# Pre-norm attention block and feed-forward block, 32 sequences on one core: first group by sequences, transposes behind the projections, one product for the shared block

### What does this kernel compute?

```python
# x: (32, 256, 128); 16 heads of 64; layer norm without scale and shift
h = silu(x @ W1.T + b1) @ W2.T + b2          # DIM 128 -> 128 -> 128
qkv = h @ Wg.T + bg                          # 128 -> 3072
q, k, v = split(qkv) into 16 heads of 64
dots = q @ k.T * 64 ** -0.5                  # per head, 256 x 256
dots = where(j >= i + 64, -inf, dots)        # the causal mask, 64 later keys allowed
out = softmax(dots) @ v                      # heads joined
attn = out @ Wo.T + bo
x = x + attn(layernorm(x))
x = x + gelu(layernorm(x) @ w1 + b1) @ w2 + b2   # hidden 512
```

### Which lines change?

- The first group's layers up to the first k and q run on each sequence's 256 columns by themselves, with semaphores of their own, in banks of their own, and ScalarE writes high parts while VectorE writes low parts. x of the first group is loaded in two halves. The query scale of the first pair is folded into the splitting.
- The key, query and value weights are loaded in pieces, into the x tile's last six groups instead of the work tile (those groups of x are loaded after the weights are split), and are split in pieces by GpSimd and ScalarE before and during units 0 to 6 of group 0. The first two v projections move into unit 0.
- In every unit both sequences' transposes come after the key and query projections. ScalarE's, VectorE's and GpSimd's orders follow: the copy of the values (ScalarE) goes ahead of k and q, and the copies of the transposed probabilities go behind them; the first reciprocal goes ahead of k and q.
- The two 64x64 copies of the block that both heads share become one multiplication by a mask of ones and zeros over 128 partitions, which also writes the zeros.
- The matmuls that fill TensorE's waits in the prologue are 128 columns wide instead of 512, on a tile of zeros, and begin before x has landed.

```diff
+RAW_GROUP = GROUPS - 6
...
-        w_raw = work[:, 0:W_O]
+        w12_raw = work[:, 0:W_G]
+        w_raw = x_all[:, RAW_GROUP * GROUP:]
...
+        FIRST_TX_PS, FIRST_M1_PS, FIRST_M2_PS = (ring[1], ring[0]), bank[2:4], bank[0:2]
+        FIRST_K_PS, FIRST_Q_PS = (pv_ps, ring[0]), (o_ps, ring[1])
+        FIRST_V_PS = (pv_ps, o_ps)
+
+
+        QK_PIECES = ((1, 2), (2, 4), (4, PAIRS))
+
+        def qk_of(t, m, first, end):
+
+            return t[:, m * HEADS * HEAD_DIM + first * P:m * HEADS * HEAD_DIM + end * P]
+
+        def seq(b):
+
+            return slice(b * SEQ, (b + 1) * SEQ)
+
+
+        WARM_BEGIN = 11
...
-            load_x(0, 1, x_in)
-            sp.dma_start(w_raw[:, W_1:W_1 + P], w1t).then_inc(w12_in, 16)
-            sp.dma_start(w_raw[:, W_2:W_2 + P], w2t).then_inc(w12_in, 16)
+            for b in range(2):
+                sp.dma_start(x_all[:, seq(b)].rearrange("p (n d) -> p n d", d=DIM),
+                             x_v[:, 2 * b:2 * b + 2, :]).then_inc((x_in, x_half_in)[b], 16)
+            sp.dma_start(w12_raw[:, W_1:W_1 + P], w1t).then_inc(w12_in, 16)
+            sp.dma_start(w12_raw[:, W_2:W_2 + P], w2t).then_inc(w12_in, 16)
             sp.dma_start(bias[:, :], biases).then_inc(bias_in, 16)
-            sp.dma_start(w_raw[:, W_G:W_O], wgt).then_inc(wg_in, 16)
+            for m in range(2):
+                sp.dma_start(qk_of(w_raw, m, 0, 1), qk_of(wgt, m, 0, 1)).then_inc(w_first_in, 16)
+            sp.dma_start(w_raw[:, W_V - W_G:W_V - W_G + 512], wgt[:, W_V - W_G:W_V - W_G + 512]).then_inc(wv_in, 16)
+            for m in range(2):
+                sp.dma_start(qk_of(w_raw, m, 1, PAIRS), qk_of(wgt, m, 1, PAIRS)).then_inc(wqk_in, 16)
+            sp.dma_start(w_raw[:, W_V - W_G + 512:], wgt[:, W_V - W_G + 512:]).then_inc(wv_half_in, 16)
             load_x(1, 2, x_1_in)
             sp.dma_start(late_raw[:, 0:W_F1 - W_O], wot).then_inc(wof_in, 16)
             sp.dma_start(late_raw[:, W_F1 - W_O:W_F2 - W_O], fw1).then_inc(wof_in, 16)
             sp.dma_start(late_raw[:, W_F2 - W_O:N_W - W_O], fw2).then_inc(wof_in, 16)
-            load_x(2, GROUPS, x_rest_in)
+            load_x(2, RAW_GROUP, x_rest_in)
+            sp.wait_ge(w_first_ready, 1)
+            sp.wait_ge(wqk_ready, len(QK_PIECES))
+            sp.wait_ge(wv_ready, 2)
+            load_x(RAW_GROUP, GROUPS, x_tail_in)
...
+                normalise(n * 2, 2 * u)
+                if first and u == 0:
+                    wv_low(1)
+                if first and u == 1:
+                    pool.wait_ge(wof_in, 48)
+                    hi_part(w_hi[:, W_O:W_F1], late_raw[:, 0:W_F1 - W_O], wo_hi_ready)
+                if u == MOMENTS_AT:
+                    inverse_deviations(it + 1, mv_ready, rstd_step, rstd_ready)
+                if u == F_MOMENTS_AT and last:
+                    inverse_deviations(0, f_mv, f_rstd_step, f_rstd)
+                if not (first and u < 2):
+                    values_parts(n - 2, (u - 2) % PAIRS)
+                normalise(n * 2 + 1, 2 * u + 1)
+                if first and u == 0:
+                    wqk_low(2)
+                if first and u == 1:
+                    pool.wait_ge(wo_hi_ready, 1)
+                    lo_part(w_lo[:, W_O:W_F1], late_raw[:, 0:W_F1 - W_O], w_hi[:, W_O:W_F1]).then_inc(wo_ready, 1)
+                if first and u == 3:
+                    hi_part(w_hi[:, W_F1:N_W], late_raw[:, W_F1 - W_O:], wf_hi_ready)
+                if first and u in (4, 6):
+                    cols = slice(*((W_F1, W_F2) if u == 4 else (W_F2, N_W)))
+                    pool.wait_ge(wf_hi_ready, 1)
+                    lo_part(w_lo[:, cols], late_raw[:, cols.start - W_O:cols.stop - W_O], w_hi[:, cols]).then_inc(wf_ready, 1)
...
-            for n, (a, b) in enumerate(((W_G, W_V), (W_V, W_O))):
-                pool.wait_ge(wg_hi_ready, n + 1)
-                pool.tensor_tensor(w_lo[:, a:b], w_raw[:, a:b], w_hi[:, a:b].bitcast(F32),
-                                   ALU.subtract).then_inc(wg_ready, 1)
-
-            pool.wait_ge(wg_ready, 2)
-            pool.wait_ge(w12_ready, 1)
-            for b in range(2):
-                pool.memset(probs_t[HEAD_DIM:P, b, 0, PT_FROM:P], 0.0)
-                last = pool.memset(probs_t[0:HEAD_DIM, b, 1, PT_FROM:P], 0.0)
-            last.then_inc(zeros_ready, 1)
-            pool.wait_ge(zeros_ready, 1)
...
+            pool.wait_ge(wv_in, 16)
+            hi_part(w_hi[:, W_V:W_V + 512], w_raw[:, W_V - W_G:W_V - W_G + 512], wv_hi_ready)
+            pool.wait_ge(s_ready, 1)
+            pool.wait_ge(wqk_in, 32)
+            wq_scale(1, 2)
+            wv_low(0)
             swap_h(0)
-
-            pool.wait_ge(wof_in, 48)
-            pool.tensor_scalar(w_hi[:, W_O:N_W], late_raw[:, :], 1.0, 1.0, ALU.mult,
-                               ALU.mult).then_inc(wof_hi_ready, 1)
-            pool.wait_ge(wof_hi_ready, 1)
-            pool.tensor_tensor(w_lo[:, W_O:N_W], late_raw[:, :], w_hi[:, W_O:N_W].bitcast(F32),
-                               ALU.subtract).then_inc(wof_ready, 1)
+            wqk_low(0)
+            wq_scale(2, PAIRS)
+            wqk_low(1)
             group(0, first=True)
...
-                if not (first and u == 0):
-                    before, p = pair_before(it, u, 1)
-                    transposes(before, 2 * p, True)
+                before, p = pair_before(it, u, 1)
+                if first and u in (0, 1, 3):
+                    pe.wait_ge(wqk_ready, (1, 2, None, 3)[u])
                 if not (last and u == PAIRS - 1):
                     run(("k", *pair_after(it, u)))
                     run(("q", *pair_after(it, u)))
                 if not (first and u == 0):
-                    transposes(before, 2 * p + 1, True)
+                    for b in range(2):
+                        transposes(before, 2 * p + b, True)
+                if first and u == 0:
+                    pe.wait_ge(wv_ready, 1)
+                    for i in range(2):
+                        do(("v", it, i), FIRST_V_PS[i])
+                if first and u == 1:
+                    pe.wait_ge(wv_ready, 2)
                 if first and u == 3:
-                    pe.wait_ge(wof_ready, 1)
+                    pe.wait_ge(wo_ready, 1)
...
+                    pe.matmul(o_ps[:, 0:P], y[:, 0:P], y[:, 0:P], start=True, stop=True)
+
+            def first_high(ps, w, a, hi_own, b):
+
+                pe.wait_ge(hi_own, 1)
+                pe.matmul(ps[:, seq(b)], w[0], a[0][:, seq(b)], start=True, stop=False)
+                pe.matmul(ps[:, seq(b)], w[1], a[0][:, seq(b)], start=False, stop=False)
+
+            def first_low(ps, w, a, own, done, b):
+
+                pe.wait_ge(own, 1)
+                pe.matmul(ps[:, seq(b)], w[0], a[1][:, seq(b)], start=False, stop=True).then_inc(done, 1)
...
+            pe.wait_ge(zeros_ready, 1)
+            keep_warm(WARM_BEGIN)
+            pe.wait_ge(consts_ready, 1)
+            first_transposes(0, xn_first, tx_first)
+            keep_warm(1)
             pe.wait_ge(w12_ready, 1)
-            do(("m1", 0, 0))
-            keep_warm(WARM[2])
-            do(("m2", 0, 0))
-            keep_warm(WARM[3])
-            pe.wait_ge(wg_ready, 1)
-            do(("k", 0, 0), FIRST_K_PS)
-            do(("q", 0, 0))
-            pe.wait_ge(wg_ready, 2)
-            do(("v", 0, 0))
-            do(("v", 0, 1), FIRST_V1_PS)
+            xnt, s_parts, h_parts = (xnt_hi, xnt_lo), (s_hi, s_lo), (h_hi, h_lo)
+            first_high(FIRST_M1_PS[0], w_parts(W_1), xnt, xnt_hi_first, 0)
+            first_transposes(1, xn_ready, tx_done)
+            first_low(FIRST_M1_PS[0], w_parts(W_1), xnt, xnt_first, m1_first, 0)
+            keep_warm(2)
+            first_high(FIRST_M1_PS[1], w_parts(W_1), xnt, xnt_hi_ready, 1)
+            first_low(FIRST_M1_PS[1], w_parts(W_1), xnt, xnt_ready, m1_done, 1)
+            keep_warm(4)
+            first_high(FIRST_M2_PS[0], w_parts(W_2), s_parts, s_hi_first, 0)
+            keep_warm(1)
+            first_low(FIRST_M2_PS[0], w_parts(W_2), s_parts, s_first, m2_first, 0)
+            keep_warm(1)
+            first_high(FIRST_M2_PS[1], w_parts(W_2), s_parts, s_hi_ready, 1)
+            keep_warm(1)
+            first_low(FIRST_M2_PS[1], w_parts(W_2), s_parts, s_ready, m2_done, 1)
+            keep_warm(1)
+            pe.wait_ge(w_first_ready, 1)
+            for b, (hi_own, own, k_own, q_own) in enumerate(((h_hi_first, h_first, k_first, q_first),
+                                                             (h_hi_ready, h_ready, k_done, q_done))):
+                products = ((FIRST_K_PS[b], W_G + HEADS * HEAD_DIM, k_own), (FIRST_Q_PS[b], W_G, q_own))
+                for ps, at, _ in products:
+                    first_high(ps, w_parts(at), h_parts, hi_own, b)
+                for ps, at, done in products:
+                    first_low(ps, w_parts(at), h_parts, own, done, b)
...
-                if not (first and u == 0):
-                    probs_t_out(n * 2 - 2, 0)
```

(117 more changed lines are left out.)

160 lines of the change are left out of this document (104 added, 56 removed).

### What does the profiler show before the change?

The page is one execution under the profiler, slowest core; times in us unless marked ns, Lnnn a source line. Parts: engine busy times, 40 slices in busy tenths (PEclk is TensorE's granted clock), DMA queues, the critical chain, the costliest instruction groups (busy, mean ns, idle before and its releaser), DMA issues.

```text
span 1190.7 us, 33073 instructions
## 1 busy us (share of the span) xinstructions
PE 1161.0 (98%) x9588; PEld 936.8 (79%) x9588; DVE 962.9 (81%) x3878; ACT 1028.5 (86%) x3030; POOL 836.4 (70%) x1463
## 2 busy tenths in 40 slices
PE   6899999999999999999999999999999999988998
PEld 3788888888888888888888888888788888766776
DVE  4788888888888888888888888888888888857996
ACT  3889989998989998998989998989899898876886
POOL 6577777677677768777777767776877777764653
PEclk8999999999999999999999999999999999998999
DMA  7000000000000000000000000000000000000111
GB/s 234 2 2 2 2 0 0 0 0 0 0 0 0 0 0 0 0 0 0 0 0 0 0 0 0 0 0 0 0 0 0 0 0 2 2 1 9 45 35 54
DMA packets 12354, 11.57 MB, mean 10 GB/s; under 512 B 544, under 2 KB 10016, under 8 KB 12192
## 3 DMA queue, kind: packets, MB, share of 16 engines
q1 hardware_dynamic: 12320, 11.16, 3.1%
HBM read 6.96 MB, written 4.19 MB: 9 GB/s over the span
## 4 chain that ended last, share of the span: by engine, by line
PE 84%; DVE 9%; ACT 3%; issue 2%; POOL 1%; DVEq 0%; POOLq 0%; ACTq 0%
PE bank L535 17%; PE bank L503 16%; PE bank L517 14%; PE bank L176 11%; PE bank L178 10%; PE bank L177 10%; DVE xn L858 2%; PE bank L514 2%; DVE o_lo L840 1%; ACT k_hi L671 1%; DVE k_lo L841 1%; DVE q_lo L841 1%; PE bank L472 1%; DVE stats L846 1%; DVE x_all L1000 1%
## 5 line engine op out<-in xcount | busy, mean ns | idle before, releaser
L326 POOL TENSOR_SCALAR work<-work,inv_sum 128x192 f32<-128x192 f32 (+1 forms) x1024 | 450.5, 466 | 256.3 <-DVE inv_sum L879 254.6
L680 ACT ACTIVATE work<-work,row_min 128x192 f32<-128x192 f32 (+1 forms) x1024 | 482.0, 474 | 35.2 <-DVE row_min L870 32.3
L870 DVE CUSTOM_DVE_ANT_0 work<-bank,mask 128x192 f32<-128x192 f32 (+1 forms) x1024 | 333.3, 386 | 41.4 <-PE bank L503 36.4
L517 PE MATMUL bank<-ident,work 128*128 128x128 f32 x1536 | 244.1, 277 | 1.6 <-DVE row_min L870 1.6
L517 PEld LDWEIGHTS bank<-ident,work 128*128 128x128 f32 x1536 | 181.1, 140 | 54.1 <-issue 19.9
L535 PE MATMUL bank<-work,v 128*64 128x256 f32 (+1 forms) x2048 | 222.0, 359 | 1.5 <-ACT o_f L671 1.5
L680 ACT ACTIVATION_READ_ACCUMULATOR work<-work,row_min 128x1 f32 x1024 | 194.8, 190 | 0.0
L535 PEld LDWEIGHTS bank<-work,v 128*64 128x64 f32 x2048 | 137.3, 136 | 59.9 <-issue 2.6
L337 POOL TENSOR_TENSOR o_lo<-o_f,o_hi 128x512 fp32r<-128x512 f32 x128 | 164.9, 1288 | 10.7
L916 DVE COPY work<-bank 128x384 f32<-128x384 f32 x256 | 138.5, 541 | 24.6 <-PE bank L517 24.0
L503 PE MATMUL bank<-k_hi,q_hi 64*128 64x192 f32 (+1 forms) x1024 | 156.4, 301 | 0.4 <-DVE q_lo L841 0.2
(11 more groups left out here) (113 smaller groups left out, 2382.4 us busy)
## 6 DMA issues: line engine op xcount, KB each, us to landing
out<-x_all SPq DMA_DIRECT2D x16, 256.0 KB, 2.3
work<-in_wgt SPq DMA_DIRECT2D x1, 1536.0 KB, 7.2
x_all<-in_x SPq DMA_DIRECT2D x2, 256.0 KB, 5.2
late_raw<-in_wot SPq DMA_DIRECT2D x1, 512.0 KB, 8.1
late_raw<-in_fw SPq DMA_DIRECT2D x2, 256.0 KB, 8.3
work<-in_w1t SPq DMA_DIRECT2D x1, 64.0 KB, 2.6
work<-in_w2t SPq DMA_DIRECT2D x1, 64.0 KB, 3.6
bias<-in_biases SPq DMA_DIRECT2D x1, 16.0 KB, 3.3
```

What stands on the lines that cost most here:

```text
L326: last = pool.tensor_scalar(a, a, inv_sum[:, s % 4, 2 * hd + i:2 * hd + i + 1], 1.0, ALU.mult, ALU.mult)
L517: last = pe.transpose(s_ps[b][hd][:, SEQ * n + P * i:SEQ * n + P * (i + 1)], own[:, at:at + P], ident[:, :])
L680: last = act.activation(a, a, ACT.Exp, bias=row_min[:, s % 4, n:n + 1], scale=-1.0, accum_out=row_sum[:, s % 4, n:n + 1])
L870: last = dve.tensor_tensor_reduce(out=probs[:, s % 4, PROBS_OFF[hd][i]:PROBS_OFF[hd][i] + KEYS[i]], in0=s_ps[s % 2][hd][:, M_OFF[i]:M_OFF[ ...
```

### How fast was the old version?

| | before |
|---|---|
| time, median of 3 runs | 1192.58 us (1192.41 to 1192.72) |
| the profiled execution's own time | 1192.54 us |
| its span in the trace | 1190.7 us |
| granted TensorE clock, share of full speed | 0.994 |
| PE busy / PEld busy | 1161.0 us (98%) / 936.8 us (79%) |
| ACT / DVE / POOL busy | 1028.5 us (86%) / 962.9 us (81%) / 836.4 us (70%) |
| chain that ended last | PE 84%, DVE 9%, ACT 3%, issue 2%, POOL 1% |

### What happened to the run time?

New time over old: 0.9861, so faster.

The changed kernel takes 1175.51 us (median of 4 runs, 1175.11 to 1176.08) against 1192.49 us before (1191.23 to 1192.72): a ratio of 0.9861, 95% interval 0.9848 to 0.9873. That is 17 us less, inside the predicted range.

What follows compares the result with a forecast made beforehand. TensorE was taken to bound the long middle, and a chain through all engines the start. The sum was 1192.6 - 7 (start) - 15 (middle) = about 1171 us, with a range of 1160 to 1184 us.

Steps and rivals of the forecast that it cites:

- The start: Way to the first scores and group 0: first scores 11 us earlier, units 0 to 3 held up 2 to 3 us; net about -7 us.
- The middle: About 125 units: projections ahead cover the transposes' waits and one switch falls away; 0.12 us per unit, -15 us.
- waits of weight loads: Middle, in 100 us: transposes wait 1.7 us for VectorE's row extremes, y transposes 1.1 us; both covered by projections ahead.
- the switch between transposes and products: Every unit: one switch to fp32r products falls away; the first product behind transposes takes about 0.08 us longer.
- the y transposes for the low query part: Middle: they wait 1.1 us in 100 us for the low query part; with the projections ahead this is covered.
- The shorter VectorE work for the shared block is off the path: Middle units: the shorter VectorE work for the shared block was called off the path, with no gain booked.
- The last units hardly change: End of the kernel: the feed-forward part and the last units hardly change; no gain booked.
- The way to the other side: Late probability copies on ScalarE stall TensorE by 0.2 us more than gained in 125 units: near 1210 us; slower 0.07.

### Why the prediction held in its total and failed in a step

The changed kernel takes 1175.51 us in place of 1192.49, where 1171 us was predicted. **The main cause of the measured gain is the new start.** With the old start and everything else of the change the kernel took 1186.38 us, 10.9 us more; in the traces 9.7 us of that lie ahead of the first scores of group 1, and 1.1 us in the feed-forward part, where that run was at half the clock for 3.4 us longer. Of the other 6 us the single multiplication that replaces two copies has about 3: alone in the old kernel it took a middle group from 64.63 to 64.40 us, and the one run of that kernel took 1188.43 us, 3.3 us less than the kernel before beside it. The new place of the transposes with the orders that go with it, for which the prediction had booked most, gains nothing that can be measured beside the new start: with the old orders and the rest of the change the kernel took 1175.89 us. Beside the old start these orders may have brought up to 2 us (1188.43 to 1186.38 us, with 1185.18 to 1188.46 as the range of the second). No run takes the new start apart, so which of its parts brings how much is argued from the traces and not shown.

- **The start: 7 us predicted net, 8.9 us found by the first scores of group 1** (90.40 to 81.55 us). The steps of half the columns and the work on one pair's weights first came as described. The first scores came at 14.69 us where 17 us was estimated, and group 0 gave back 4.8 us where 4 was booked (1.4 for two v projections and 2 to 3 for waits). The likely reason for the low estimate is that the old silu product and low part (3.74 and 2.08 us) were taken as work to be halved. The product was mostly a hold: it takes 3.73 us beside GpSimd's subtraction over 2048 weight columns and 0.79 us otherwise, and with that subtraction cut into pieces of 256 columns 0.69 us. It ends 0.5 us after that subtraction over 2048 columns does. The Trainium skill, page "SBUF — State Buffer", section "Who interferes with whom", says that a DVE instruction "with two SBUF inputs contends with a GpSimd instruction that reads SBUF", and that the ports they share are an exclusive lock, where the order of issue decides who waits. Both instructions here are of these kinds, and the traces agree: beside pieces of 256 columns the product took 0.69 us, and the piece that began 0.03 us after it took 1.24 us where the undisturbed ones took 0.72 to 0.74. But the cutting alone left the kernel at 1191.17 us. GpSimd's weight work (9.25 us in pieces) still stood ahead of the v products, and they ahead of the scores: TensorE waited 3.36 us for it. That points to the two other parts of the new start, the weights of one pair ahead and the v products behind the first scores; no run leaves out one of them. The clock helped too: at half from 19.4 to 26.2 us before, full until past the first scores after. But by the first scores of group 1 both kernels had 6.8 us at half.

- **The middle: 15 us predicted, 3.7 us found** (14 groups at 0.19 us, and 1.1 us in the last); with the old orders and the rest of the change a middle group took 64.40 us, so none of what the 14 groups gained is the orders'. This is the step that failed, in three terms. First, waits of weight loads were taken for time of TensorE. The loads of the transposes waited 1.7 us for VectorE between 300 and 400 us, and their idle time fell from 54.1 to 17.3 us over the kernel, but the matmuls of these transposes had been idle for only 1.6 us in all: a load's wait ended while matmuls before it still ran. Second, the switch between transposes and products costs nothing when it is taken away: transposes, projections and transposes take 2.90 to 2.91 us in the old order in seven of eight units and 2.92 to 2.95 us in the new. Third, the one wait that was real and was named, of the y transposes for the low query part in unit 5, gave 0.28 us a group, and the other seven units took all of it back: against the kernel with the old orders and everything else of the change, unit 6 takes 0.13 us more and unit 7 0.07 us more, and the group 64.44 us in place of 64.40. Which of the moved steps costs that is not shown.

- **"The shorter VectorE work for the shared block is off the path": wrong in one unit of eight.** Two copies take 0.45 us and the product 0.28 us, twice a unit. In unit 1, where VectorE also computes moments and GpSimd inverse deviations, TensorE waited for GpSimd's low part of the values (the weight load of the output projection waited 0.21 us), and with the product alone in the old kernel the unit takes 7.73 us in place of 7.99. The moments come 0.29 us earlier there, and GpSimd waits for them 0.20 us in place of 0.49.

- **"The last units hardly change": wrong by 2.6 us.** With no projections to cover it, the old last unit ran through VectorE's late reciprocal, 3.46 us of GpSimd's normalising and then its splitting, for which ScalarE waited 3.97 us. The new order takes this apart: with the old start and the new orders that stretch took 15.6 us in place of 18.2. The early reciprocal and splitting alone brought 0.9 us of it, and putting the transposes and copies back in the changed kernel cost 1.6 us. A further 1.2 us lie in the feed-forward part. There the clock was at half for 3.4 us in place of 6.8, but a kernel with 6.8 us had that part as short (120.2 against 120.0 us), so the clock is not shown to be the whole cause.

- **The way to the other side did not come.** The late copies never held the scores of a middle unit by the 0.2 us more that it needed: no unit takes more than 0.13 us longer on the mean; ScalarE is busy for 88% between 300 and 400 us. What could have made the change slower was another coupling. With the reciprocal and GpSimd's splitting moved early in the old kernel, and nothing else, it took 1203.38 us, and the changed kernel with its transposes and copies moved back took 1186.83 us. In both, unit 1 grows (by 0.7 and 0.6 us against the kernel that was edited, on the mean of the middle groups): GpSimd waits for VectorE's moments (3.3 and 3.0 us in one of the groups), then computes the inverse deviations, and then splits the values before it normalises what TensorE needs next, and TensorE waits. With the moments or the splitting in the place that goes with them the stall is gone (7.77 and 7.73 us). So the new orders hold together, and together they gain nothing that can be measured beside the new start.

- **The total came near by luck.** The middle was put 11 us too high, the start 2 us and the last stretch 4 us too low, and these errors cancel in part; the total is 4.5 us off.

### What carries over to other kernels?

Read what a reorder can save from the matmuls' own starts, from the first of one block to the first of the next, and not from waits of weight loads; a block that already takes the sum of its matmuls has nothing to give. Where engines hand work to each other in every unit, move their orders together, and test a reorder by putting all of it back: putting back a part of it measured a stall of 11 us that was no property of that part. In a prologue look for an instruction that takes several times what it takes in the loop, and then ask what stands behind it in program order, since the next wait may take the gain.

### What did the runs show that was not expected?

- VectorE's instruction gets in between two of GpSimd's when GpSimd runs back to back, and then GpSimd is the one held: with 12 pieces the product took 0.69 us, and the piece beside it 1.24 us where the undisturbed ones took 0.72 to 0.74. The pieces cost GpSimd 2.0 us more in all (9.25 us against 7.27), 1.0 of it in the two pieces held.
- Two kernels with the same start and first scores 0.05 us apart (14.69 and 14.64 us) had different clocks in group 0: two stretches of 3.4 us at 1.2 GHz after a wait of TensorE of 2.19 us, against none after a wait of 1.43 us, where the stretch from the first v product of unit 0 to the next scores took 4.60 us in place of 5.98. The time of group 0 was 66.86 us against 63.96 us.
